# Two adaLN transformer layers on one core: the turns of the pipeline written out, the last residual added by VectorE and stored from the load queue

### What is the reference?

```python
# x: (32, 256, 128)
for L in (0, 1):
    sa, ca, ga, sb, cb, gb = modulation(c[L])          # per sequence, 128 features each
    h = layernorm(x) * (1 + ca) + sa
    x = x + ga * attn[L](h)        # L0: linear attention with decays, L1: RWKV time mix and channel mix
    h = layernorm(x) * (1 + cb) + sb
    x = x + gb * ffn[L](h)         # down(silu(gate(h)) * up(h)), inputs and weights quantized in blocks of 16
return x
```

### What does the change do?

The loop is gone: each engine's twenty turns are written out, with constants in place of registers; waits that only the written-out turns had (`freed_at_ends`) now stand in all of them. TensorE's step `b6r_1` only turns the four blocks of `gcol[1]`. VectorE gets a step `add_rows`, behind the reciprocal of the attention's denominators, that adds them to `xb` in place, out of PSUM. ScalarE's copy and its store are gone; the SyncE queue, which loads `x`, issues the store ahead of the load of its turn.

```diff
         def turns(eng, body):
-            for n in range(6):
-                body(n)
-            with eng.Fori(3, PAIRS // 2) as m:
-                body(2 * m)
-                body(2 * m + 1)
-            for n in range(PAIRS, PAIRS + 4):
+            for n in range(PAIRS + 4):
                 body(n)
...
+            def store(j):                                  # SyncE
+                sp.wait_ge(s_x4, j + 1)
+                sp.dma_start(out_v[j, :, :, :], of_pair(xb, j)).then_inc(s_out[j % 2], 16)
+
             def body(n):
+                do(store, n - 4)
                 do(load_x, n)
...
             def b6c(l, i):                                 # ScalarE
-                if l == 0:
-                    act.wait_ge(s_x2mm, i + 1)
-                    if not (isinstance(i, int) and i < 2):
-                        act.wait_ge(s_out[i % 2], 8 * i - 8 * (i % 2))
-                    rows_out("a1", i, "f0_x", of_pair(xb, i), s_x2)
-                else:
-                    act.wait_ge(s_x4mm, i + 1)
-                    s.activation(of_pair(xb, i), bank("f1_x").rearrange("p (t h) -> p t h", h=H), ACT.Copy).then_inc(s_x4, 1)
+                act.wait_ge(s_x2mm, i + 1)
+                if i >= 2:
+                    act.wait_ge(s_out[i % 2], 8 * i - 8 * (i % 2))
+                rows_out("a1", i, "f0_x", of_pair(xb, i), s_x2)
...
                 do(layer(b5, 0), n - 2, 0)
-                do(layer(b6c, 1), n - 4)
                 do(a3t, n - 1)
-                do(store, n - 4)
                 do(layer(b5, 0), n - 2, 1)
...
             def b6r_1(j):                                  # TensorE
...
-                rows_of(bank("f1_x"), of_pair(xb, j))
-                add_columns(bank("f1_x"), gcol[1]).then_inc(s_x4mm, 1)
+                for t in range(NT):
+                    last = t_.transpose(bank("f1_x")[:, t * P:(t + 1) * P], gcol[1][:, t * P:(t + 1) * P], ident)
+                last.then_inc(s_x4mm, 1)
...
+            def add_rows(j):                               # VectorE
+                dve.wait_ge(s_x3, j + 1)
+                dve.wait_ge(s_x4mm, j + 1)
+                v.tensor_tensor(of_pair(xb, j), of_pair(xb, j), bank("f1_x").rearrange("p (t h) -> p t h", h=H), ALU.add)\
+                    .then_inc(s_x4, 1)
...
                 do(a5, n - 1, 1)
+                do(add_rows, n - 4)
                 do(mean_f1, n - 3)
```

More of the change, by code:

```diff
@@ L858, in body @@
                 do(a6s, n - 1)
[L860 to L863, removed]
             s.preload_act_table_set("silu_and_others")
```

### What did one profiled run look like?

How to read it: one execution, slowest core, us unless ns; L and a number is a source line. 1 busy time by engine, 2 the same in 40 slices (tenths; PEclk the granted TensorE clock), 3 DMA queues, 4 the chain that set the end, 5 groups by cost and what they waited for, 6 DMA issues and landing times.

```text
span 1417.1 us, 19485 instructions
## 1 busy us (share of the span) xinstructions
PE 1199.9 (85%) x5610; PEld 723.4 (51%) x5610; DVE 1123.0 (79%) x1619; ACT 1062.4 (75%) x2849; POOL 219.3 (15%) x286
## 2 busy tenths in 40 slices
PE   5465888989899998989898988999898989978664
PEld 2133364655555564646455554646465555546443
DVE  5838587979889797979798897979698898964523
ACT  5252868789797978797897979797888979687553
POOL 1000203021211212030212111020212121110000
PEclk9576998999999999999999999999899999999686
DMA  4000000000000000000000000000000000000000
GB/s 130 0 1 8 1 3 6 2 15 1 15 1 16 1 15 2 8 8 0 16 0 15 0 15 1 15 0 8 9 0 15 0 15 1 8 1 8 1 8 7
DMA packets 21486, 13.45 MB, mean 9 GB/s; under 512 B 1552, under 2 KB 20624, under 8 KB 21392
## 3 DMA queue, kind: packets, MB, share of 16 engines
q1 hardware_dynamic: 12944, 8.29, 1.9%
q10 hardware_dynamic: 8448, 4.20, 1.0%
HBM read 8.28 MB, written 4.19 MB: 9 GB/s over the span
## 4 chain that ended last, share of the span: by engine, by line
PE 63%; ACT 14%; DVE 12%; issue 8%; POOL 2%; SPq 0%; ACTq 0%; DMA 0%; DVEq 0%; POOLq 0%
PE ps L1101 11%; PE ps L1213 6%; PE ps L1310 4%; PE ps L924 4%; PE ps L1303 4%; PE ps L1180 3%; PE ps L1012 3%; PE ps L1016 3%; PE ps L1250 3%; PE ps L904 3%; PE ps L1251 2%; ACT hq L507 2%; PE ps L977 2%; PE ps L938 2%; POOL rstd_of_a L416 2%
## 5 line engine op out<-in xcount | busy, mean ns | idle before, releaser
L1101 PE MATMUL ps<-wguT,hqcol 128*128 128x352 f32 x512 | 175.4, 485 | 20.5 <-ACT hqcol L681 12.5
L1562 DVE TENSOR_TENSOR_SCAN state<-beta,outer 128x512 f32<-128x512 f32 x128 | 149.2, 1206 | 0.0
L1101 PEld LDWEIGHTS ps<-wguT,hqcol 128*128 128x128 f32 x512 | 97.0, 199 | 82.1 <-issue 30.8
L423 POOL TENSOR_TENSOR var_of_f<-squares_f,eps_sum 128x4 f32<-128x4 f32 x32 | 11.9, 373 | 670.2 <-ACT hq L507 670.2
L1412 DVE SCALAR_TENSOR_TENSOR hid<-hidcol,hid 128x1408 f32<-128x1408 f32 (+1 forms) x68 | 106.2, 1566 | 7.7 <-ACT hidcol L698 7.6
L1213 PE MATMUL ps<-hidcol,wdT 128*128 128x256 f32 (+1 forms) x384 | 94.2, 390 | 0.0
L1634 DVE TENSOR_TENSOR hid<-th,ps 128x352 f32<-128x352 f32 x128 | 63.4, 512 | 32.1 <-PE ps L1101 19.6
L904 PE MATMUL ps<-const,hq 128*128 128x128 f32 x128 | 35.2, 347 | 54.2 <-ACT hq L497 53.3
L977 PE MATMUL ps<-state,const 128*32 128x512 f32 x256 | 73.4, 867 | 7.7 <-DVE state L1588 7.4
L1588 DVE TENSOR_TENSOR state<-state,qshare 128x1024 f32<-128x1024 f32 x64 | 76.8, 1222 | 2.2
L705 ACT ACTIVATE hidcol<-ps 128x512 f32<-128x512 f32 x64 | 38.1, 595 | 51.9 <-PE ps L1180 51.9
(11 more groups left out here) (234 smaller groups left out, 3246.9 us busy)
## 6 DMA issues: line engine op xcount, KB each, us to landing
xa<-in_x SPq DMA_DIRECT2D x16, 256.0 KB, 2.7
out<-xb ACTq DMA_DIRECT2D x16, 256.0 KB, 2.2
const<-in_const SPq DMA_DIRECT2D x1, 848.0 KB, 6.8
state<-in_wmod SPq DMA_DIRECT2D x1, 768.0 KB, 4.6
outer<-in_wqk SPq DMA_DIRECT2D x1, 256.0 KB, 4.7
ex<-in_w_gate_up SPq DMA_DIRECT2D x2, 128.0 KB, 3.0
fw_key<-in_fw_key SPq DMA_DIRECT2D x1, 256.0 KB, 2.9
fw_val<-in_fw_val SPq DMA_DIRECT2D x1, 256.0 KB, 3.7
```

The source lines that it names most:

```text
L1101: t_.matmul(bank(f"f{l}_{'gu'[g]}{t}")[:, 0:I_FF], hqcol[l][:, t * P:(t + 1) * P], wguT[:, l, g, :], start=True, stop=True).then_inc(s_gu[ ...
L1562: return v.tensor_tensor_scan(state[:, m, c, :], beta[:, m, :], src, 0.0, ALU.mult, ALU.add)
```

### How long did it take before?

| | before |
|---|---|
| median of 3 runs | 1418.07 us (1416.13 to 1418.85) |
| profiled execution, its own time | 1419.27 us |
| its span in the profile | 1417.1 us |
| TensorE (PE) busy | 1199.9 us, 85% |
| VectorE (DVE) busy | 1123.0 us, 79% |
| ScalarE (ACT) busy | 1062.4 us, 75% |
| GpSimd (POOL) busy | 219.3 us, 15% |
| chain that ended last | PE 63%, ACT 14%, DVE 12%, issue 8%, POOL 2% |
| bytes moved by DMA | 13.45 MB, mean 9 GB/s |

### Did it help?

The kernel now needs 1.2% less time.

| | before | after |
|---|---|---|
| median | 1418.46 us (1416.13 to 1419.54, 4 runs) | 1401.37 us (1401.06 to 1402.43, 4 runs) |
| ratio | 1 | 0.9883, 95% interval 0.9866 to 0.99 |
| span of the profiled execution | 1417.1 us | 1399.3 us |
| DVE busy | 1123.0 us | 1129.5 us |
| PE busy | 1199.9 us | 1177.3 us |

A forecast was written before the change was run, and what follows sets the result against it. The stage was taken as not set by TensorE alone, with VectorE working there without a break. 1418 - 13 - 2 = 1403 us, put at 1404 since the loop's edge may be partly hidden; range 1395 to 1414.

The forecast's parts named there:

- The loop: Ten of the twenty turns, looped before: written out, they should run as the earlier straight ones, 13 us less.
- The code load: Instruction loading for the written-out turns: straight turns already carry it, so no new cost expected there.
- The residual: Identity product off TensorE (1.02 us a turn), addition on VectorE: saving mostly lost waiting for the store, -2 us over 16 turns.
- 1 us that might have been hidden: Allowance for the loop's edge being partly hidden already: forecast raised from 1403 to 1404 us.
- the 1 us that the prediction named there and left out: Behind the last turn: TensorE saves 1 us, the addition replaces a copy of like length; not counted in the sum.
- The rival: Straight code fetched too slowly, addition's 0.7 us on VectorE's chain in 16 turns, loop's edge hidden: +11 us, 1429 us; slower 0.07.

### Why was the prediction right?

It said that the time falls from 1418 to 1404 us (1395 to 1414); measured were 1401.37 us. It named three things.

1. The loop: ten turns that ran in a loop should run as the earlier straight ones, 13 us less. This is the main cause, and shown: with the turns of the kernel before written out alone, it took 1402.71 us against 1417.95 beside it; with the loop put back and everything else of the change kept, it took 1419.25 us. Between the profiled executions of the kernel before and the one written out, 11.6 us lie in nine turns of the former loop. The cost sits at the loop's jump back: four times in the trace VectorE's first operation is 2.5 to 2.7 us late, 10.2 us in all, and ScalarE's 1.6 to 1.8 us; four instruction packets are loaded at each, and TensorE waits some 2 us for ScalarE. That the loading is what stops the engines is read from the trace, where packets and stops coincide; no run varied it alone. The Trainium skill, "Runtime: NRT & Kernel Launch", section "Instruction fetch mechanics", states that prefetch is purely sequential and that a taken branch whose target isn't in the window forces a DMA fetch of the target page; the trace agrees, with the packets and the 2.5 us.

2. The code load: "I expect no new cost there". It holds. The two instruction queues moved 1.18 MB (0.79 + 0.39) where they had moved 0.96 MB (0.57 + 0.39), and no turn starts with VectorE or ScalarE waiting for issue, though six instruction packets are loaded in a turn (540 to 620 us).

3. The residual: TensorE's saving is mostly given back to a wait for the store, -2 us over 16 turns. The mechanism is shown, and the size was a little too kind. In a turn TensorE came 0.90 us earlier, ScalarE wrote `xb` 0.02 us earlier. Over nine written-out turns the kernel with the old residual took 692.39 us and the one with the new residual 692.78 us: +0.4 us in place of some -1, from one profiled execution of each, so the 0.4 us is not distinct from nothing. Taken alone in the looped kernel, the new residual gave 1419.25 us, ratio 1.0001 (0.9982 to 1.0019). With the addition placed in front of the reciprocal the store left 4.2 us earlier in the turn, the wait of 0.44 us was gone, and nine turns took 688.01 us. So the saving existed, 0.5 us a turn, and the placement of the addition spent it.

The sum came out 2.6 us too high. By the medians the term that was too small is the loop's: 13 us predicted, less 1 us that might have been hidden, and 15.2 us measured with the turns written out alone (10 to 21 us by its interval, so 13 us is not ruled out). In the traces the ten turns of the loop gave 11.7 us (from the first `rope` of turn 6 to that of turn 16: 781.71 us before, 770.00 after), and 1.7 of these are not the stop that the prediction had read: at the last return TensorE's clock fell as well.

The other 6.1 us between the profiled spans lie outside the loop. 3.1 us lie ahead of turn 6 (it starts at 387.01 us before, at 383.92 after), where both kernels are straight. A part of them is the granted clock, a mean of 0.87 before and 0.97 after between 215 and 255 us. They are not shown to belong to the change: with the loop put back turn 6 started at 387.73 us, and with the turns written out and the addition taken earlier at 387.21 us. 3.0 us lie behind the start of turn 16. Of these, 1.2 us lie behind the last scaling of `gcol` (6.2 us from its start to the end before, 5.0 after), where the identity product is missing: the 1 us that the prediction named there and left out. Another 1.4 us are the last down product in front of it, 4.45 us before and 3.04 after, at a mean granted clock of 0.60 (1404.7 to 1411 us) and 0.73 (1388.6 to 1394.3 us); with the old residual written out it was 0.60 too, and with the new residual in the loop 0.74. Why the clock differs there stays open. So what the residual gained lies behind the last scaling or just ahead of it, and not in the 16 turns where the forecast had put 2 us. Between the medians of the two written-out kernels the new residual is worth 1.3 us, within their spread; that the 2 us come near it is luck.

The rival, straight code fetched too slowly and VectorE's addition on the path of every turn, 1429 us, did not happen in either half: taken to an earlier place, the same addition left the turn shorter.

### What carries over to other kernels?

Price a loop by the time between equal operations of successive turns, at its return and away from it: here each return cost some 2.5 to 3 us, on turns of 77 us, and only a comparison with straight turns of the same kernel showed it. When a product is taken from the busiest engine, follow the buffer: look at which write waits for the new last reader (here a store, 2.2 us behind its issue), and put the step that feeds this reader as early in its engine's order as its input allows. A step that is moved to another engine with room can still cost by its place there, not by its length.

### What did the runs show of the hardware?

The jump back stops ScalarE and VectorE for different times, 1.6 to 1.8 and 2.4 to 2.7 us, in both kernels with a loop, and four instruction packets are loaded at each. The Trainium skill, "Advanced Engine Details and Errata", section "Control Flow Timing", gives about 108 ns for a compare-and-branch; the stops seen here are more than ten times as long. Straight code loaded 1.18 MB of instructions in 1399 us without such a stop on these two engines. In place, the addition of 128x512 f32 with one operand in PSUM took 0.63 us on VectorE (median of 16).
